# An eight-way split pattern, PSUM copies of two operands and an earlier start of two transfers in a cross-network tower

**Profile.** How to read it: one execution, slowest core, us unless ns; L and a number is a source line. 1 busy time by engine, 2 the same in 40 slices (tenths; PEclk the granted TensorE clock), 3 DMA queues, 4 the chain that set the end, 5 groups by cost and what they waited for, 6 DMA issues and landing times.

```text
span 510.0 us, 5048 instructions
## 1 busy us (share of the span) xinstructions
PE 493.0 (97%) x1601; PEld 295.4 (58%) x1601; DVE 445.6 (87%) x407; ACT 334.1 (66%) x481; POOL 397.5 (78%) x255
## 2 busy tenths in 40 slices
PE   5688899999999999999999999999999999999998
PEld 2377655655556665656565665656565665656762
DVE  2379899999999999999999999999999999989720
ACT  2365859485775859496675859495775859586622
POOL 6478889978898888879798888889798887747350
PEclk9989999999999999999999999999999999999998
DMA  4766683918265472909174552809183552902000
GB/s 140 220 167 166 136 221 89 251 22 230 53 170 121 134 157 61 228 13 253 31 192 99 143 148 88 204 18 243 34 219 72 159 130 69 221 0 84 0 0 0
DMA packets 25499, 63.56 MB, mean 125 GB/s; under 512 B 7105, under 2 KB 12641, under 8 KB 21634
## 3 DMA queue, kind: packets, MB, share of 16 engines
q1 hardware_dynamic: 21378, 62.20, 46.9%
q0 software_dynamic: 4096, 1.06, 2.2%
HBM read 61.66 MB, written 1.57 MB: 124 GB/s over the span
## 4 chain that ended last, share of the span: by engine, by line
PE 85%; DVE 5%; DMA 3%; issue 3%; SPq 2%; ACT 1%; POOL 1%; DVEq 0%; ACTq 0%
PE y L584 40%; PE y L561 11%; PE y L574 11%; PE y L563 11%; PE y L546 9%; DMA x_rows<-gathered 2%; DVE z_plain L413 1%; DVE z_whole L413 1%; PE h1a L661 1%; DVE rest_whole L394 1%; SPq L297 1%; PE h1b L661 1%; DMA rot<-x_rows 1%; PE y L552 1%; POOL gathered L329 1%
## 5 line engine op out<-in xcount | busy, mean ns | idle before, releaser
L347 POOL TENSOR_TENSOR z_low<-z_whole,z_high 128x1024 fp32r<-128x1024 f32 (+1 forms) x103 | 230.3, 2268 | 35.1 <-ACT z_high L676 34.8
L584 PE MATMUL y<-z_plain,w_plain 128*128 128x512 f32 (+1 forms) x544 | 237.4, 569 | 0.9 <-DVE z_plain L413 0.8
L584 PEld LDWEIGHTS y<-z_plain,w_plain 128*128 128x128 f32 x544 | 102.5, 190 | 85.9 <-issue 77.6
L329 POOL DMA_INDIRECT gathered<-table,idx x128 | 122.4, 956 | 34.4 <-issue 32.8
L676 ACT ACTIVATE z_high<-z_whole 128x1024 fp32r<-128x1024 f32 (+1 forms) x103 | 101.8, 1004 | 53.2 <-DVE z_whole L413 51.7
L561 PE MATMUL y<-z_high,w_high 128*128 128x512 f32 (+1 forms) x272 | 126.4, 467 | 3.0 <-ACT z_high L676 3.0
L563 PE MATMUL y<-z_high,w_low 128*128 128x512 f32 (+1 forms) x272 | 102.9, 381 | 0.0
L574 PE MATMUL y<-z_low,w_high 128*128 128x512 f32 (+1 forms) x272 | 88.5, 427 | 0.9 <-POOL z_low L347 0.9
L676 ACT ACTIVATE rest_parts<-rest_whole 32x512 fp32r<-32x512 f32 (+1 forms) x51 | 30.8, 604 | 71.7 <-DVE rest_whole L394 70.9
L561 PEld LDWEIGHTS y<-z_high,w_high 128*128 128x128 f32 x272 | 51.7, 190 | 29.9 <-ACT z_high L676 15.1
L574 PEld LDWEIGHTS y<-z_low,w_high 128*128 128x128 f32 x272 | 49.8, 188 | 24.3 <-issue 13.9
(11 more groups left out here) (82 smaller groups left out, 467.6 us busy)
## 6 DMA issues: line engine op xcount, KB each, us to landing
xrep<-x_rows SPq DMA_DIRECT2D x120, 256.0 KB, 9.2
rot<-x_rows SPq DMA_DIRECT2D x30, 512.0 KB, 6.1
rot<-x_rows SPq DMA_DIRECT2D x19, 256.0 KB, 3.1
gathered<-table,idx POOLq DMA_INDIRECT x128, 4.1
xrep<-x_rows SPq DMA_DIRECT2D x16, 128.0 KB, 3.8
rest_rot<-x_rows SPq DMA_DIRECT2D x15, 128.0 KB, 2.1
w_staging<-w SPq DMA_DIRECT2D x2, 512.0 KB, 5.3
w_plain<-w SPq DMA_DIRECT2D x2, 512.0 KB, 6.7
```

The lines of the kernel that those rows point to most:

```text
L329: nc.gpsimd.indirect_dma_start(out=gathered[:, u, q * EMB:(q + 1) * EMB], out_offset=None, in_=table, in_offset=bass.IndirectOffsetOnAxis( ...
L347: nc.gpsimd.tensor_tensor(out=z_low[:, no % SPLIT_RING, :, 0:n], in0=z_whole[:, whole_no[layer, c, k] % WHOLE_RING, :, 0:n], in1=z_high[:, ...
L584: last = nc.tensor.matmul(y_of(layer, c)[:, 0:cols[c]], w_plain[layer][:, j, t, :], z_plain[:, no % PLAIN_RING, t, 0:cols[c]], start=k + t ...
```

**Old kernel.**

| | before |
|---|---|
| measured time, median of 3 runs | 511.96 us (510.17 to 513.12) |
| time of the profiled execution | 512.79 us |
| its span | 510.0 us |
| TensorE matmuls busy | 493.0 us (97%) |
| VectorE busy | 445.6 us (87%) |
| GpSimd busy | 397.5 us (78%) |
| ScalarE busy | 334.1 us (66%) |
| granted TensorE clock, mean | 0.993 |
| GpSimd low parts (L347) | 103 instructions, mean 2268 ns |
| VectorE low parts (L440) | 33 instructions, mean 1160 ns |
| VectorE product of the rest rows (L394) | 17 instructions, mean 2958 ns |
| chain that ended last | TensorE 85%, VectorE 5%, DMA 3%, issue 3%, SyncE's queue 2% |

**Task.**

```python
def _cin_forward(x, Ws, bs):          # x: 512 x 32 x 16, Ws[i]: 128 x (32 * G)
    x0 = x
    h = x
    xs = []
    for i in range(n_layers):         # three layers
        B, F, E = x0.shape
        G = h.shape[1]                # 32, then 64, 64
        z = (x0[:, :, None, :] * h[:, None, :, :]).reshape(B, F * G, E)
        y = jax.nn.relu(jnp.einsum('oc,bce->boe', Ws[i], z) + bs[i][None, :, None])
        if i != n_layers - 1:
            half = y.shape[1] // 2
            x_keep, h = (y[:, :half, :], y[:, half:, :])
        else:
            x_keep, h = (y, y)
        xs.append(x_keep)
    return jnp.sum(jnp.concatenate(xs, axis=1), axis=2)
...
h = jnp.concatenate([z, dense_ctx], axis=1)
h = jnp.maximum(h @ W_top1 + b_top1, 0.0)
h = jnp.maximum(h @ W_top2 + b_top2, 0.0)
y = h @ W_top3
```

**Patch.**

1. The pattern of eight units goes from PPSSPSDP to PPDSSPDS: three plain, three S and two D units where there were four, three and one. The ring of high and low parts has six places instead of five. In layer 2 of the last chunk D units are still treated as S, as before.
2. From chunk 1 on, one operand of VectorE's rest product and one of its layer 0 products are read from PSUM. ScalarE copies them (`copy_bases`) into the banks of h1, which are idle between layer 2 of the chunk before last and the new h1. The evacuation of a layer is cut into `evacuate_h` and `evacuate_kept`, with waits that keep the banks until VectorE has read them.
3. The weights of layer 2 are loaded in the first transfers. The rows of chunk 1 are stored before the replicated rows of chunk 0 are loaded, and the load of the rest rows no longer waits for the layer 0 products of the chunk before.
4. Twelve warm-up matmuls instead of ten. In layer 2, ScalarE evacuates layer 0 of the next chunk after its third high part and not after its second.

```diff
--- before.py
+++ after.py
@@ -33,7 +33,7 @@
 
 
 
-KINDS = "PPSSPSDP"
+KINDS = "PPDSSPDS"
 SPLIT_UNITS = [k for k in range(UNITS) if KINDS[k] != "P"]
 PLAIN_UNITS = [k for k in range(UNITS) if KINDS[k] == "P"]
 SPLITS = len(SPLIT_UNITS)
@@ -42,14 +42,14 @@
 PLAIN_RING = 4
 WHOLE_RING = 3
 PSUM_RING = 1
-SPLIT_RING = 5
+SPLIT_RING = 6
 LAG = 2
 LOW_LAG = 3
 XREP_PARTS = 2
 
 
 
-WARM_UPS = (10, 2)
+WARM_UPS = (12, 2)
 
 
 def chunk_lookups(batch):
@@ -178,6 +178,11 @@
         y = [ps("y0", COLS), ps("y1", COLS)]
         h = [[ps(f"h{layer}{turn}", COLS) for turn in "ab"] for layer in range(2)]
         z_psum = ps("z_psum", PSUM_RING * UNIT * COLS)[:].rearrange("p (r u n) -> p r u n", r=PSUM_RING, u=UNIT)
+
+
+
+        rest_base = h[1][0][0:FIELDS, :]
+        pair_base = h[1][1][:]
         mlp = [z_psum[:, t // UNIT, t % UNIT, :] for t in range(PSUM_RING * UNIT)] + [h[0][t][:] for t in range(TURNS)]
 
         def rows_of(tile, row, count, n):
@@ -223,6 +228,7 @@
         h_ready = [[sem(f"h{layer}{turn}_ready") for turn in "ab"] for layer in range(2)]
         kept_ready = [sem("kept0_ready"), sem("kept1_ready"), sem("kept2_ready")]
         h1_copied = sem("h1_copied")
+        base_ready = sem("base_ready")
         kept01_summed = sem("kept01_summed")
         kept2_summed = sem("kept2_summed")
         dense_cleared = sem("dense_cleared")
@@ -252,6 +258,8 @@
             sp.dma_start(bias_sb[:], biases).then_inc(bias_loaded, 16)
             sp.dma_start(w_whole[1], w1[:, PLAINS:UNITS]).then_inc(w_loaded[1], 16)
             sp.dma_start(w_plain[1][:], w1[:, 0:PLAINS]).then_inc(w_loaded[1], 16)
+            sp.dma_start(w_whole[2], w2[:, PLAINS:UNITS]).then_inc(w_loaded[2], 16)
+            sp.dma_start(w_plain[2][:], w2[:, 0:PLAINS]).then_inc(w_loaded[2], 16)
 
             def store_x0(c):
                 u = c % 2
@@ -264,7 +272,6 @@
                 sp.wait_ge(x0_stored[c % 2], 32 * (c // 2 + 1))
                 if c:
                     sp.wait_ge(rest_made, c)
-                    sp.wait_ge(plain_made, plain_no[0, c - 1, UNITS0 - 1] + 1)
                 at = x0_dram[c]
                 n = cols[c]
 
@@ -273,6 +280,8 @@
                                    ap=[[n * step, count] for step, count in dims] + [[1, n]])
 
                 sp.dma_start(rest_rot[:, :, 0:n], window(0, (1, FIELDS), (FIELDS // 2, 2))).then_inc(rest_loaded, 16)
+                if c:
+                    sp.wait_ge(plain_made, plain_no[0, c - 1, UNITS0 - 1] + 1)
                 sp.dma_start(rows_of(rot[:], 0, 1, n), window(0, (1, FIELDS), (0, QUARTER))).then_inc(rot_loaded[0], 16)
                 for k in range(UNITS0):
                     sp.dma_start(rows_of(rot[:], 1 + UNIT * k, UNIT, n),
@@ -296,13 +305,14 @@
                         dst = rows_of(xrep[SPREAD * g:SPREAD * (g + 1), u, :, :], per * q, per, cols[c])
                         sp.dma_start(dst, src).then_inc(xrep_loaded[u][q], 16)
 
+            store_x0(0)
             for c in range(chunks):
-                store_x0(c)
+                if c >= 2:
+                    store_x0(c)
                 load_rot(c)
+                if c == 0:
+                    store_x0(1)
                 load_xrep(c)
-                if c == 0:
-                    sp.dma_start(w_whole[2], w2[:, PLAINS:UNITS]).then_inc(w_loaded[2], 16)
-                    sp.dma_start(w_plain[2][:], w2[:, 0:PLAINS]).then_inc(w_loaded[2], 16)
                 if c == 1:
                     sp.wait_ge(dense_cleared, 2)
                     for g in range(3):
@@ -391,8 +401,11 @@
                     dve.wait_ge(rest_low, c)
                     dve.wait_ge(rest_high, 3 * c)
                 n = cols[c]
+                if c:
+                    dve.wait_ge(base_ready, 2 * c)
                 nc.vector.tensor_tensor(out=rest_whole[:, 0:n], in0=rest_rot[:, 1, 0:n],
-                                        in1=rest_rot[:, 0, 0:n], op=ALU.mult).then_inc(rest_made, 1)
+                                        in1=rest_base[:, 0:n] if c else rest_rot[:, 0, 0:n],
+                                        op=ALU.mult).then_inc(rest_made, 1)
 
             def make_layer0(c):
                 n = cols[c]
@@ -404,7 +417,8 @@
                     nc.vector.tensor_tensor(
                         out=z_plain[:, no % PLAIN_RING, :, 0:n],
                         in0=rows_of(rot[:], 1 + UNIT * k, UNIT, n).rearrange("p (t n) -> p t n", t=UNIT),
-                        in1=rows_of(rot[:], 0, 1, n).unsqueeze(1).to_broadcast([P, UNIT, n]),
+                        in1=(pair_base[:, 0:n] if c else rows_of(rot[:], 0, 1, n)
+                             ).unsqueeze(1).to_broadcast([P, UNIT, n]),
                         op=ALU.mult).then_inc(plain_made, 1)
 
             def multiply(layer, c, k, to):
@@ -702,17 +716,35 @@
                     round_high(rest_parts[FIELDS * part:FIELDS * (part + 1), 0:cols[c]],
                                rest_whole[:, 0:cols[c]]).then_inc(rest_high, 1)
 
-            def evacuate(layer, c):
+            def copy_bases(c):
+                n = cols[c]
+                if c >= 2:
+                    act.wait_ge(plain_made, plains_to[2, c - 2])
+                    act.wait_ge(split_made, splits_to[2, c - 2])
+                act.wait_ge(rest_loaded, 16 * (c + 1))
+                nc.scalar.activation(rest_base[:, 0:n], rest_rot[:, 0, 0:n], ACT.Copy).then_inc(base_ready, 1)
+                act.wait_ge(rot_loaded[0], 32 * (c + 1))
+                nc.scalar.activation(pair_base[:, 0:n], rows_of(rot[:], 0, 1, n), ACT.Copy).then_inc(base_ready, 1)
+
+            def evacuate_h(layer, c):
                 n = cols[c]
                 acc = y_of(layer, c)
                 if layer == 0:
                     act.wait_ge(rest_used, c + 1)
                 else:
                     act.wait_ge(split_used, splits_to[1, c])
+                    if c + 1 < chunks:
+                        act.wait_ge(rest_made, c + 2)
                 up = slice(HALF, P)
                 bias = bias_sb[up, layer:layer + 1]
                 for at in (0, HALF):
                     relu(h[layer][0][at:at + HALF, 0:n], acc[up, 0:n], bias).then_inc(h_ready[layer][0], 1)
+
+            def evacuate_kept(layer, c):
+                n = cols[c]
+                acc = y_of(layer, c)
+                up = slice(HALF, P)
+                bias = bias_sb[up, layer:layer + 1]
                 if layer == 0:
 
                     if c >= 2:
@@ -730,6 +762,8 @@
                     flat = kept01[:, c % 2, 0:n]
                 else:
                     act.wait_ge(h1_copied, c + 1)
+                    if c + 1 < chunks:
+                        act.wait_ge(plain_made, plain_no[0, c + 1, UNITS0 - 1] + 1)
                     flat = h1_flat[:, 0:n]
                 for g in range(QUARTER):
                     at = HALF + SPREAD * ((g + 1) % TURNS)
@@ -763,9 +797,12 @@
             make_w_high(1)
             act.wait_ge(bias_loaded, 16)
             make_rest_high(0, (0, 1, 2))
-            evacuate(0, 0)
+            evacuate_h(0, 0)
+            evacuate_kept(0, 0)
             for c in range(chunks):
                 turn_h(0, c)
+                if 0 < c < chunks - 1:
+                    copy_bases(c + 1)
                 for j, k in enumerate(SPLIT_UNITS):
                     make_high(1, c, k)
                     if j == 1 and c:
@@ -776,16 +813,20 @@
                     make_dense_high()
                 if c == 0:
                     make_w_high(2)
+                if c == 0:
+                    copy_bases(1)
                 if c + 1 < chunks:
                     make_rest_high(c + 1, (0, 1, 2))
                 else:
                     make_sums_high(c)
-                evacuate(1, c)
+                evacuate_h(1, c)
+                evacuate_kept(1, c)
                 turn_h(1, c)
                 for j, k in enumerate(SPLIT_UNITS):
                     make_high(2, c, k)
-                    if j == 1 and c + 1 < chunks:
-                        evacuate(0, c + 1)
+                    if j == 2 and c + 1 < chunks:
+                        evacuate_h(0, c + 1)
+                        evacuate_kept(0, c + 1)
             evacuate2(chunks - 1)
             act.wait_ge(top_loaded, 16 * 5)
             for t in range(tiles1):
```

**Estimate beforehand.** The prediction took TensorE, without idle time from 75 us on, to set the time. Its sum was 511.96 - 7.2 (full chunks) - 0.6 (half chunks) - 1.5 (start) + 0.5 (end) = 503.2 us, range 499.5 to 508.5 us.

**After the run.** Slower: a run takes 1.1% more time than it did.

The changed kernel takes 516.2 us (median of 11 runs, 514.03 to 519.2); the kernel before takes 511.01 us (median of 11, 509.22 to 513.12). The ratio is 1.011, 95% interval 1.0089 to 1.0132, so the change makes the kernel 1.1% slower. (The ratios here are those on record, and differ from the quotients of the medians by about 0.1%.) The prediction was 503.2 us with a range of 499.5 to 508.5 us.

A forecast was written before the change was run, and what follows sets the result against it.

The forecast's parts named there:

- the new order of transfers at the start: At the start, chunk 1's store goes ahead of chunk 0's replicated rows: 1 to 2 us gained.
- The price of the units: On TensorE, a split unit takes 1.38 us against 1.72 us plain, saving 0.68 us a full chunk, to 27.80 us at best.
- the loop that takes part of the gain: In each full chunk, loops as long as TensorE's work were expected to hold the chunk at 28.0 us.
- the way through both layers of VectorE's work: From h1 through VectorE's two layers to the last S unit's end: 27.2 us, or 27.8 with a 0.60 us wait.
- that round GpSimd's: The loop round GpSimd's own work in a full chunk: some 27.7 us.
- the strongest way to slower: The S unit ending a layer makes VectorE, ScalarE and GpSimd wait: 28.8 us a chunk, 516 us; any slower result 0.06.
- The price of the PSUM operand: VectorE's rest product with one operand in PSUM: estimated 0.7 us, where it took 3.39 us with both in SBUF.
- five lows in a row at the end: At the kernel's end, GpSimd makes five low parts in succession: perhaps less than 1 us lost, 0.5 us in the sum.
- 7.2 us for the full chunks: Fifteen full chunks, expected to fall from 28.48 to 28.0 us each: about 7 us gained, 7.2 us in the sum.
- 0.6 us for the half ones: The two half-width chunks: about 0.6 us gained from the cheaper split units.
- 1.5 us for the start: The start: chunk 1's store, 8.00 us on the chain, goes ahead of the replicated rows; 1.5 us gained in the sum.

**Why the prediction was wrong.**

**What made the kernel slower.** (TensorE goes through 17 chunks of columns, the first two half as wide as the others. In a split unit, a high and a low part stand for the whole product.) It was the order of work in the first five chunks, not the split pattern. With three pieces of work moved to other places in their queues and nothing left out, the changed kernel takes 505.78 us against 510.57 us for the kernel before (ratio 0.9904); as it was written it takes 516.2 us (ratio 1.011). The three cost together 2.1% of the time, some 10.5 us by the ratios. The new pattern, with the PSUM operands that make room for it on VectorE, gives back about 4.5 us from chunk 5 to chunk 16.

**The main cause: a copy that waits in front of work that is ready.** The change has ScalarE copy two operands for the next chunk into PSUM, ahead of the high parts of layer 1. In chunk 1 the copy waited 4.05 us for the rotated rows, VectorE's low part then waited 6.09 us for its high part, and TensorE stood still for 5.64 us, with the clock at 0.50 of full speed from 52 to 56 us behind it; chunk 1 to chunk 2 took 24.7 us and not 19.3. From the copy of chunk 4 on the rows are there in time. The copies of chunks 2 and 3 come too early for them; that this is because the two half chunks give too little work to cover gather, store and load was not tested by itself. With the copy of chunk 2 alone moved behind the high parts, the wait came back at chunk 3 (TensorE idle for 5.08 us) and the kernel took 516.28 us. With both moved it took 511.24 us, 5.6 us less by the ratios than as it was written, the most of any single mend. The Trainium skill, in "PSUM — Partial Sum Buffer", section "Engine vs sequencer instructions", says that ScalarE's, VectorE's and GpSimd's queues are strict FIFO; the trace agrees, as the high part of a product made from 43.97 us on starts at 51.33 us, right behind the copies.

**The second: two low parts for the dense inputs.** They come once, between layer 2 of chunk 3 and layer 1 of chunk 4, and took VectorE 2.89 + 0.68 us. Before, the same two took 1.56 + 0.68 us, and the chunk was only 0.3 us longer than the later ones (28.78 against 28.48 us): VectorE was done with layer 2 at 117.68 us, 3.7 us before TensorE began layer 1 at 121.38, and had the next product ready in that time. In the changed kernel it is done at 124.04 us and TensorE could go on at 127.20, a lead of 3.2 us. So the lead is 0.5 us shorter, and the two parts take 1.33 us longer: the new pattern ends the layer with an S unit, whose low part GpSimd makes from 124.02 to 126.42 us, and VectorE's first dense part ends 0.54 us behind it, as it ended 0.55 us behind GpSimd's earlier end (118.72 us) before. Together they give TensorE's 1.87 us of idle time. The chunk took 31.9 us and not 28.1: behind the idle time comes the dip of the clock, and without the dip layer 1 still took 13.1 us and not 12.05 (129.08 to 142.20 us with the copy of chunk 2 alone moved), as TensorE then follows VectorE's units with no lead. With the two parts moved to VectorE's wait for h1, and nothing else changed, the kernel took 512.11 us.

**The third: weights ahead of the gathers.** I counted a gain of 1 to 2 us for the new order of transfers at the start. The order as such did help: with the weights of layer 2 put back behind chunk 0's replicated rows, and the store of chunk 1 left ahead of these, layer 0 of chunk 1 starts 1.0 us earlier than in the kernel before. But the weights, which I did not price, hold up the gathers of chunk 0: the last wait for them on the chain took 5.59 us where it took 2.67, the first store started at 12.92 us and not at 10.01, and TensorE's first layer 0 3.0 us later. With the weights back, the kernel took 512.97 us. Twelve warm-up matmuls seem then to be in the way: VectorE has the first product ready at 17.17 us, but TensorE, busy with them without a pause, starts layer 0 at 18.48 us, where it started at 17.42 with ten. A run with ten was not made.

**What of the prediction was right.** The price of the units: I put a split unit 0.34 us below a plain one and a chunk at 27.80 us at best and 28.0 us in the likeliest case; it is 28.09 us. What I had wrong is the loop that takes part of the gain. I had counted the way through both layers of VectorE's work (27.2 to 27.8 us) and that round GpSimd's (27.7 us). Neither is on the chain that ended last. This one is, from the end of layer 1 to the end of layer 2 of a chunk of the changed kernel:

```profile
284.18 0.66 ACT h1a L687
...
286.00 1.21 DVE z_plain L427
...
295.16 1.07 ACT z_high L690
296.30 2.42 POOL z_low L357
298.77 0.73 PE y L588 x2
299.50 3.43 PE y L598 x8
```

The last unit of layer 2 is made by VectorE, rounded by ScalarE and finished by GpSimd at 298.72 us, and TensorE does its last two low products and then layer 1 behind it. TensorE shows no idle time of its own there, but the six products with low parts at the end of layer 2 take 1.71 us (297.62 to 299.33), and 1.37 at the end of layer 1 (281.93 to 283.30). The layers take 12.37 and 12.05 us (258.88 to 271.25 and 271.25 to 283.30 us): some 0.3 us a chunk go to this loop, from h1 through VectorE's layer 2 and the last S unit and then TensorE's own layer 1. It is the wait for the S unit at the end of a layer that I had named as the strongest way to slower, at 0.3 us a chunk and not the 1 us of a chunk of 28.8 us.

The price of the PSUM operand was right as well: I estimated 0.7 us for the rest product, and it took 0.67. The Trainium skill, in "SBUF — State Buffer", section "🔬 SBUF: two separate sides", says that a VectorE operation with two SBUF inputs and a GpSimd operation that reads SBUF lock each other out for a whole instruction. The trace agrees in two places: the rest product took 3.39 us and ended just behind GpSimd's low parts (273.96 and 273.41 us), and the first dense low part took 2.89 us beside a low part of GpSimd's, and 0.75 us where GpSimd's ended 0.2 us after its start.

I had allowed 0.5 us for five lows in a row at the end. TensorE waited 0.53 us for the last of them, but the stretch from layer 0 of chunk 16 to the end is as long as before (62.66 and 62.70 us).

**The step that failed.** The prediction took 7.2 us for the full chunks, 0.6 us for the half ones and 1.5 us for the start off the 511.96 us before, and added 0.5 us for the end. The 7.2 us hold roughly (0.41 us a chunk from chunk 5 on, where 0.48 were counted). The term of 1.5 us for the start has the wrong sign and size, and the 0.6 us for the half chunks went down with it: up to layer 0 of chunk 5 the change costs 8.95 us. I read the balance of the engines in one full chunk and took it for the whole kernel; I did not ask of each new instruction what it waits for in the first chunks, nor which work comes once only and lived on a lead that the change uses up, nor what the early weights would hold up; these waits stood in the sum at nothing.

**What stays open.** The savings of the single moves do not add up: 5.6, 4.7 and 3.5 us by the ratios, 13.8 us together, where all of them save 10.5 us. The intervals leave some 3 us of play in such a difference, so the times alone hardly show it. The traces do, at layer 0 of chunk 5: 6.3, 4.5 and 4.9 us earlier for the copies, the dense parts and the weights alone, 15.7 us together, and 11.6 us earlier with all three. At layer 0 of chunk 4 the copies save 5.6 us, the weights 4.2 and both, in the kernel with all three, 7.8: 2.0 us are counted twice, in part because with the weights moved the wait for the copy of chunk 2 is shorter by itself (TensorE idle for 4.67 us). The dip of the clock at 129 us, 0.7 us, is missing in each of the three and so is counted twice too often, 1.4 us. The last 0.7 us the kernel with the dense parts moved had ahead of their place, where nothing was changed. The slow clock at 129 us (granted 0.53 of full speed from 129 to 132 us, so the lower level of 1.2 GHz for nearly all of it) came in the changed kernel's trace. In the traces of the kernels with the copies or the weights alone moved, the same wait of 1.87 us was followed by full clock, and the chunk took 31.2 us in both, 0.7 us less than with the dip. The clock differs at the end as well: from layer 0 of chunk 16 to the end it took 62.7 us in both the kernel before and the changed one, and 64.1 us with the weights alone moved, 64.2 with the copies, where the clock stayed at 0.50 for some 6 us of the perceptron and not for some 3.5. What decides that, these runs do not show; differences of 1.5 us between single traces can come from it.

**What to carry to other kernels.**

Moving an operand with a copy on another engine adds a wait to that engine's queue. Put the copy as late as its reader allows, behind everything that is ready earlier, and check it in the shortest and first iterations, where transfers have had the least time. When a change uses up an engine's lead, look for work that is done only once on that engine: what cost 0.3 us beside a lead cost 3.8 us without one (the dip of the clock included), and 0.4 us in a wait that is there in every round. And look at what the other engines now do beside it: a low part of GpSimd's made one VectorE instruction 1.33 us longer. Transfers that are needed late should not stand ahead of the transfers that the first results wait for.

**What the runs showed that I had not expected.**

One mended wait out of two was worth nothing: the kernel with the copy of chunk 2 moved took 516.28 us and the one with the copies of chunks 2 and 3 moved 511.24 us. TensorE was 6.4 us ahead at chunk 2 and had lost all of it at chunk 3.

About 1 MB of weights (640 and 384 KB) issued at 4.93 and 5.41 us delays small gathers that were issued from 3.36 us on: by its own row the wait for them grew by 2.9 us, though the median landing of such transfers was 5.5 to 6.2 us after their issue, so at about 10.4 and 11.6 us here, while the wait for the gathers lasts until 12.90 us.
